# A retention layer in a twelve-phase decoder: gate product ahead of the root, the norm weight folded into the output weight, the output product one group later, two sequences in turn

## The chip, the cores and the metric

One core of a Trainium2 chip runs the whole program. The metric is the device time of one execution in microseconds (us). The kernel before took 4865.45 us as the median of three runs (4858.15 to 4870.6). TensorE (PE) multiplies matrices, VectorE (DVE) and ScalarE (ACT) work on rows and read PE's results from PSUM, GpSimd (POOL) works on data in SBUF, and SyncE (SP) issues DMAs.

## The reference

The program is a decoder of four layers with three parts each. Every part reads the normalised stream and adds its result to it. The change lies in one of the twelve, the retention part of the fourth layer (128 sequences of 64 rows, width 128, 4 heads, key width 32, value width 64):

```python
q, k = rotary(x @ Wq), rotary(x @ Wk)          # 4 heads of 32
q = q * Dk ** -0.5
v = x @ Wv                                     # 4 heads of 64
decay = where(n >= 0, gamma ** n, 0)           # n = row - column
scores = einsum('bhtd,bhsd->bhts', q, k) * decay
o = einsum('bhts,bhsd->bhtd', scores, v)
rms = sqrt(mean(o * o, axis=-1) + 1e-5)        # per row and head
o = o / rms * gn_weight                        # gn_weight has 64 entries
g = x @ Wg
return (o.reshape(b, t, 256) * g) @ Wo         # then x + this
```

## The kernel before, in words

The stream `x` (8192 rows of 128) stays in SBUF. The phases run one after the other with a barrier of all engines between them, so a phase's time adds to the total. `retention_phase` (names beginning with L3a) takes the rows in 16 groups of 4 tiles of 128 rows; a tile holds two sequences. `each_pair` writes groups 0, 1, 14 and 15 out and loops over the rest in pairs. Each engine has its own program for a group, in a fixed order, and waits for the others by semaphores: nothing is planned at run time.

For group g, PE first makes the four query and key products of group g+1 (`q_and_k`, line 1935). `weigh(g)` (line 1969) multiplies scores and values: 32 products of 64x64, one for each sequence half `b`, tile and head, where `b` chooses the upper or lower 64 partitions both of the operands and of the result. ACT copies the result to `o` (line 1913) and squares it (line 1914), and PE makes the gates (`gates`, line 1939 with `wg`). DVE sums the squares (line 2058), POOL takes the power -0.5 (line 1892), and DVE multiplies `o` by the root (line 2065), by the norm weight (line 2066) and by the gate (line 2068, semaphore `og`). Values, weighted sum and gates share the two PSUM banks of `ps_v`, so `values(g+1)` (line 1939 with `wv`) waits for `og`. DVE then applies the decay to the next scores (`decayed`, line 2041). PE transposes the gated rows (`turn_gated`, line 1984), ACT copies them (line 1921), PE multiplies by the output weight (`output`, line 1993), and DVE adds to `x` (line 2074). Beside that runs the norm of group g+2: `norm.stats` (lines 698 to 703), POOL (686, 688), `norm.rows` (712), `norm.turn` on PE (724), `norm.keep` on ACT (738). The transposed gated rows use the banks of the scores, and `q_and_k` of the next group but one waits for ACT to have copied them.

Every matrix product in float32 shows in the trace as two records, so 32 products are 64.

Of the kernel before, what the change touches and what calls it, by code (L numbers as in the profile page):

```python
# [17 lines left out]
ALU = mybir.AluOpType  # L18
# [3 lines left out]
P = 128  # L22
D = 128
B, SEQ = 128, 64
N = B * SEQ
TILES = N // P
TPG = 4
# [29 lines left out]
class Core:  # L57
# [15 lines left out]
    def sb(self, ctx, name, shape, dt=F32):  # L73
        return ctx.enter_context(self.nc.sbuf_tensor(name, shape, dt))
# [5 lines left out]
def bc(ap, axis, n):  # L80

    ap = ap.unsqueeze(axis)
    shape = list(ap.shape)
    shape[axis] = n
    return ap.to_broadcast(shape)
# [14 lines left out]
def first(g):  # L100
    return isinstance(g, int) and g == 0


def final(g):
    return isinstance(g, int) and g == GROUPS - 1
# [6 lines left out]
def has(g):  # L112

    return not (isinstance(g, int) and g >= GROUPS)
# [629 lines left out]
def sems(core, phase, names):  # L744
    return {n: core.nc.alloc_semaphore(f"{phase}_{n}") for n in names.split()}
# [1092 lines left out]
def retention_phase(core):  # L1838
# [6 lines left out]
    nc, dram, x, ident = core.nc, core.dram, core.x, core.ident  # L1845
    H, DK, DV = 4, 32, 64
    EPS = 1e-5
    s = sems(core, "L3a", "loaded qk rot v vc scores pT o sq ss root g og ogT ogTc y x step")
    ROT_STEPS, END_STEPS = 2, 4
    with ExitStack() as ctx:  # L1850
        sb = lambda n, shape: core.sb(ctx, f"L3a_{n}", shape)
        norm = Norm(core, ctx, "L3a", bufs=2)
        wqk = sb("wqk", [P, 4, D])
        wv, wg, wo = sb("wv", [P, H * DV]), sb("wg", [P, H * DV]), sb("wo", [P, 2, D])
        gnw = sb("gnw", [P, DV])
        turn = sb("turn", [P, 2, SEQ])
        decay = sb("decay", [P, H, SEQ])
        rot = sb("rot", [P, 2, 2, GT])
# [8 lines left out]
        ps_s = bank[:, 0:4, 0:TPG * SEQ]  # L1867
        ps_og = bank[:, 0:2, :]
        ps_y = bank[:, 6, :]
        LOADS = 8  # L1870
        with nc.Block("L3a") as block:
            @block.sync
            def _(sp):
                for dst, src in ((wqk[:, :, :], dram["L3_wqk"]), (wv[:, :], dram["L3_attn_Wv"]), (wg[:, :], dram["L3_attn_Wg"]),
                                 (wo[:, :, :], dram["L3_attn_Wo"].rearrange("(c p) d -> p c d", p=P)),
                                 (gnw[:, :], dram["L3_attn_gn_weight"].unsqueeze(0).to_broadcast([P, DV])),
                                 (turn[:, :, :], dram["c_turn"]), (decay[:, :, :], dram["c_decay"]), (expo[:, :], dram["c_expo"])):
                    sp.dma_start(dst, src).then_inc(s["loaded"], 16)

            @block.gpsimd  # L1880
            def _(pool):
# [14 lines left out]
            @block.scalar  # L1896
            def _(act):
                def values_in(m):
                    act.wait_ge(s["v"], m + 1)

                    act.wait_ge(s["o"], m)
                    nc.scalar.copy(v[:, :, :].rearrange("p t n -> p (t n)"), ps_v).then_inc(s["vc"], 1)

                def group(g, par):
                    if first(g):
                        norm.keep(act, 0, 0)
                        norm.keep(act, 1, 1)
                        values_in(0)
                    act.wait_ge(s["o"], g + 1)

                    act.wait_ge(s["og"], g)
                    act.wait_ge(s["ogT"], g)
                    nc.scalar.copy(o[:, :, :].rearrange("p t n -> p (t n)"), ps_v)
                    nc.scalar.activation(sq[:, :, :].rearrange("p t n -> p (t n)"), ps_v, ACT.Square).then_inc(s["sq"], 1)
                    if has(g + 2):
                        norm.keep(act, g + 2, par)
                    if has(g + 1):
                        values_in(g + 1)
                    act.wait_ge(s["ogT"], g + 1)
                    act.wait_ge(s["y"], g)  # L1920
                    nc.scalar.copy(ogT[:, :, :], ps_og).then_inc(s["ogTc"], 1)

                each_pair(act, group, 2)

            @block.tensor
            def _(pe):
# [15 lines left out]

                def values(m, par):

                    pe.wait_ge(s["og"], m)
                    by_tile(wv, par, s["v"])

                def scores(m):
# [11 lines left out]
                def weigh(g):  # L1960
                    pe.wait_ge(s["pT"], g + 1)
                    pe.wait_ge(s["vc"], g + 1)
                    pe.sem_inc(core.waited, 1)
                    for b in range(2):
                        r = slice(SEQ * b, SEQ * b + SEQ)
                        for t in range(TPG):
                            for h in range(H):
                                n = H * t + h
                                last = nc.tensor.matmul(ps_v[r, DV * n:DV * n + DV], pT[r, h, t, :], v[r, t, DV * h:DV * h + DV],
                                                        start=True, stop=True)  # L1970
                    last.then_inc(s["o"], 1)

                def gates(g, par):

                    pe.wait_ge(s["sq"], g + 1)
                    by_tile(wg, par, s["g"])
# [10 lines left out]
                def output(g):  # L1987
                    pe.wait_ge(s["ogTc"], g + 1)

                    pe.wait_ge(s["x"], g)  # L1990
                    for t in range(TPG):
                        for c in range(2):
                            last = nc.tensor.matmul(ps_y[:, P * t:P * t + P], ogT[:, c, P * t:P * t + P], wo[:, c, :],
                                                    start=(c == 0), stop=(c == 1))
                    last.then_inc(s["y"], 1)

                def group(g, par):
                    if first(g):
                        norm.turn(pe, 0, 0)
                        q_and_k(0, 0)  # L2000
                        norm.turn(pe, 1, 1)
                        values(0, 0)
                        scores(0)
                    if has(g + 1):
                        q_and_k(g + 1, 1 - par)
                    weigh(g)
                    gates(g, par)
                    if has(g + 1):
                        scores(g + 1)
                    if has(g + 2):  # L2010
                        norm.turn(pe, g + 2, par)
                    if has(g + 1):
                        values(g + 1, 1 - par)
                    turn_gated(g)
                    output(g)

                each_pair(pe, group, 2)

            @block.vector
            def _(dve):  # L2020
                dve.wait_ge(s["loaded"], 16 * LOADS)

                def rotate(m):
                    link = Chain(dve, s["step"], (ROT_STEPS + END_STEPS) * m - (0 if first(m) else END_STEPS), ROT_STEPS)
# [11 lines left out]
                def decayed(m):  # L2036
# [4 lines left out]
                        last = nc.vector.tensor_tensor(pT[:, h, :, :], ps_s[:, h, :].rearrange("p (t q) -> p t q", t=TPG), bc(decay[:, h, :], 1, TPG), ALU.mult)  # L2041
                    last.then_inc(s["pT"], 1)

                def group(g, par):
                    if first(g):
                        for n in range(2):
                            norm.stats(dve, n)
                            norm.rows(dve, n, n)
                        rotate(0)
                        decayed(0)  # L2050
                    if has(g + 2):
                        norm.stats(dve, g + 2)
                    if has(g + 1):
                        rotate(g + 1)
                    steps = (ROT_STEPS + END_STEPS) * g + ROT_STEPS * (2 if has(g + 1) else 1)
                    link = Chain(dve, s["step"], steps, END_STEPS)
                    dve.wait_ge(s["sq"], g + 1)
                    link(nc.vector.tensor_reduce(ss[:, 0, :], sq[:, :, :].rearrange("p t (h n) -> p (t h) n", h=H), AX.X, ALU.add))
                    nc.vector.tensor_scalar(ss[:, 1, :], ss[:, 0, :], 1.0 / DV, EPS, ALU.mult, ALU.add).then_inc(s["ss"], 1)
                    if has(g + 2):  # L2060
                        norm.rows(dve, g + 2, par)
                    dve.wait_ge(s["root"], g + 1)
                    o3 = o[:, :, :].rearrange("p t (h n) -> p (t h) n", h=H)
                    of = o[:, :, :].rearrange("p t n -> p (t n)")
                    link(nc.vector.tensor_tensor(o3, o3, bc(ss[:, 2, :], 2, DV), ALU.mult))
                    link(nc.vector.tensor_tensor(o3, o3, bc(gnw[:, :], 1, TPG * H), ALU.mult))
                    dve.wait_ge(s["g"], g + 1)
                    nc.vector.tensor_tensor(of, ps_v, of, ALU.mult).then_inc(s["og"], 1)
                    if has(g + 1):
                        decayed(g + 1)  # L2070
                    dve.wait_ge(s["y"], g + 1)
                    xg = x[:, bass.ds(g * TPG, TPG), :]
                    link(nc.vector.memset(norm.pace[:, :], 0.0))
                    nc.vector.tensor_tensor(xg, xg, ps_y.rearrange("p (t d) -> p t d", t=TPG), ALU.add).then_inc(s["x"], 1)
                    link.close()

                each_pair(dve, group, 2)
    retire(core, s)
# [1035 lines left out]
```

## Time and profile before

| what | value |
|---|---|
| median of 3 runs | 4865.45 us |
| profiled execution, time | 4880.38 us |
| its span | 4878.6 us |
| PE, DVE, POOL, ACT busy over the span | 73%, 62%, 41%, 39% |
| mean granted TensorE clock | 0.828 |
| the stage L3a, first load to barrier | 3550.4 to 3977.4 us |

The shares are means over twelve stages with different limits. The chain of work that the page follows back from the end covers only the last phase. What the changed stage is worth is therefore read in its own stretch, from the timeline: what ended last before each instruction.

### The profile page before, as it was taken

The numbers are of one execution on the slowest core, as the hardware profiler recorded it, in microseconds if no ns is written. First come the engines' busy times: TensorE is split into PE (matmuls) and PEld (weight loads), VectorE is DVE, ScalarE is ACT, GpSimd is POOL, SyncE is SP. The second block draws the span as 40 slices with busy tenths as digits, with TensorE's granted clock in tenths as the row PEclk, the third lists the DMA queues.
The fourth block names the chain that finished last, engine by engine and source line by source line (L and its number), as shares of the span: only waits on it lengthen the run. The fifth ranks groups of instructions, "written<-read, shape, count | busy, mean of one in ns | idle before, by whom it ended". The sixth has DMA issues, their size and how long they took to land. (4 is left out here: it accounts for less than half of the span.)

```text
span 4878.6 us, 118922 instructions
## 1 busy us (share of the span) xinstructions
PE 3566.5 (73%) x43656; PEld 2585.0 (53%) x43656; DVE 3015.9 (62%) x7797; ACT 1888.4 (39%) x3915; POOL 1995.7 (41%) x2077
## 2 busy tenths in 40 slices
PE   5797399809979797999895894205467769978985
PEld 4465288706646575666664663203245546655653
DVE  5797443449979742666664897982145549945433
ACT  2475044407857532333332772002111127723321
POOL 1486534468868521000000782107611123345435
PEclk9898599959989887999997996555578879957997
DMA  9200067610010000000001002203410000004662
GB/s 363 69 15 11 34 212 231 195 33 2 0 37 15 10 0 25 2 2 2 2 2 26 19 13 90 66 23 46 88 30 0 0 12 16 11 28 128 187 196 74
DMA packets 230451, 282.24 MB, mean 58 GB/s; under 512 B 44608, under 2 KB 172032, under 8 KB 229952
## 3 DMA queue, kind: packets, MB, share of 16 engines
q1 hardware_dynamic: 201088, 227.60, 15.5%
q0 software_dynamic: 28832, 44.15, 3.9%
q10 hardware_dynamic: 224, 6.29, 0.4%
q8 instruction: 205, 3.36, 0.3%
q14 instruction: 102, 0.84, 0.1%
HBM read 172.73 MB, written 105.22 MB: 57 GB/s over the span
## 5 line engine op out<-in xcount | busy, mean ns | idle before, releaser
L2194 POOL TENSOR_TENSOR L2a_rt<-L2a_mv,L2a_lift 128x4 f32<-128x4 f32 x16 | 3.2, 198 | 557.5 <-DVE L2a_mv L2451 557.5
L2464 DVE TENSOR_TENSOR L2a_act<-banks,L2a_sig 128x512 f32<-128x512 f32 x128 | 88.5, 691 | 227.6 <-ACT L2a_sig L2258 227.4
L1132 POOL DMA_INDIRECT sorted_rows<-L3f_xn,L3f_there x128 | 124.9, 976 | 156.6 <-DVE L3f_there L1452 110.6
L1132 POOL DMA_INDIRECT sorted_rows<-L0f_xn,L0f_there x128 | 124.9, 976 | 154.9 <-DVE L0f_there L1452 112.6
L2358 PEld LDWEIGHTS banks<-L2a_square,L2a_aT 128*128 128x128 f32 x1024 | 133.2, 196 | 82.8 <-ACT L2a_aT L2262 72.2
L1500 DVE TENSOR_TENSOR L0f_yo<-banks,L0f_wc 128x256 f32<-128x256 f32 x80 | 33.9, 424 | 205.8 <-PE banks L1349 205.6
L1349 PEld LDWEIGHTS banks<-L0f_wc,L0f_h 128*128 128x128 f32 x1280 | 155.4, 192 | 4.1
L1336 PE MATMUL banks<-L0f_xT,L0f_wc 128*128 128x256 f32 x640 | 156.0, 388 | 0.0
L1349 PE MATMUL banks<-L0f_wc,L0f_h 128*128 128x128 f32 x1280 | 155.6, 275 | 0.0
L2344 PE MATMUL banks<-L2a_fold,L2a_xrT 128*128 128x512 f32 x256 | 141.8, 637 | 14.7 <-issue 13.2
L1215 ACT ACTIVATE L0f_h<-banks,L0f_wc 128x256 f32<-128x256 f32 x320 | 132.0, 470 | 48.1 <-PE banks L1336 47.6
L2355 PE MATMUL banks<-L2a_fold,L2a_xrT 128*128 128x512 f32 x256 | 142.5, 639 | 7.8 <-DVE L2a_dh L2474 7.7
L1143 POOL DMA_INDIRECT L0f_yg<-sorted_rows,L0f_back x128 | 125.7, 982 | 49.1 <-issue 35.9
L2358 PE MATMUL banks<-L2a_square,L2a_aT 128*128 128x128 f32 x1024 | 145.3, 286 | 0.0
L1143 POOL DMA_INDIRECT L3f_yg<-sorted_rows,L3f_back x128 | 122.0, 953 | 49.0 <-issue 36.0
L269 POOL TENSOR_TENSOR L1a_sc<-L1a_sc,L1a_mx 128x1024 f32<-128x1024 f32 x64 | 121.8, 1903 | 49.3 <-DVE L1a_mx L571 48.6
L269 POOL TENSOR_TENSOR L2x_sc<-L2x_sc,L2x_mx 128x1024 f32<-128x1024 f32 x64 | 121.8, 1903 | 46.5 <-DVE L2x_mx L571 45.5
L269 POOL TENSOR_TENSOR L0x_sc<-L0x_sc,L0x_mx 128x1024 f32<-128x1024 f32 x64 | 121.9, 1904 | 45.5 <-DVE L0x_mx L571 45.0
L269 POOL TENSOR_TENSOR L1x_sc<-L1x_sc,L1x_mx 128x1024 f32<-128x1024 f32 x64 | 121.8, 1903 | 41.6 <-DVE L1x_mx L571 40.9
L1489 DVE TENSOR_TENSOR L3f_h<-banks,L3f_gs 128x384 f32<-128x384 f32 x80 | 44.4, 555 | 143.9 <-PE banks L1315 129.6
L1336 PEld LDWEIGHTS banks<-L0f_xT,L0f_wc 128*128 128x128 f32 x640 | 118.6, 196 | 13.6
L2819 POOL DMA_INDIRECT L2f_row<-L2f_rows,L2f_idx x64 | 63.2, 987 | 142.6 <-DVE L2f_idx L2921 123.4
(726 smaller groups left out, 11479.5 us busy)
## 6 DMA issues: line engine op xcount, KB each, us to landing
L0f_wc<-in_L_cat SPq DMA_DIRECT2D x80, 578.0 KB
sorted_rows<-zero SPq DMA_DIRECT2D x4, 10752.0 KB, 61.0
L3f_wc<-in_L3f_cat SPq DMA_DIRECT2D x80, 384.0 KB
L0f_rt<-sorted_rows SPq DMA_DIRECT2D x80, 128.0 KB
sorted_rows<-L0f_yo SPq DMA_DIRECT2D x80, 128.0 KB
L3f_rt<-sorted_rows SPq DMA_DIRECT2D x80, 128.0 KB
sorted_rows<-L3f_yo SPq DMA_DIRECT2D x80, 128.0 KB
L0x_kv<-in_ctxT SPq DMA_DIRECT2D x16, 256.0 KB
```

The source lines that it names most:

```text
L269: nc.gpsimd.tensor_tensor(out3, out3, bc(mx[:, t % TPG, :], 2, SEQ), ALU.subtract).then_inc(s["soft"], 1)
L1132: nc.gpsimd.indirect_dma_start(rows_d, bass.IndirectOffsetOnAxis(there[:, par, 2 * t + c:2 * t + c + 1], 0), norm.xns[par][:, t, :], None) ...
L1143: nc.gpsimd.indirect_dma_start(yg[:, par, t, c, :], None, rows_d, bass.IndirectOffsetOnAxis(back[:, par, 2 * t + c:2 * t + c + 1], 0)).the ...
L1215: last = nc.scalar.activation(h[:, q, ST * f:ST * f + ST], ps_up[q][b][:, ST * (f % 2):ST * (f % 2) + ST], ACT.Relu, bias=wc[:, i % PER, F ...
L1336: last = nc.tensor.matmul(ps_up[q][b][:, ST * (f % 2):ST * (f % 2) + ST], wc[:, n, P * f:P * f + P], xT[:, q, :], start=True, stop=True)
L1349: last = nc.tensor.matmul(ps_y[q][:, P * a:P * a + P], h[:, q, ST * f + P * a:ST * f + P * a + P], wc[:, n, UPW + P * f:UPW + P * f + P], ...
L1489: V.tensor_tensor(h[:, q, :], ps_up[q][1][:, 0:WIDE], gs[:, q, :], ALU.mult).then_inc(s["h"], 1)
L2344: mm(b_hid, xrT[:, t, :], fold[:, 0, HH * half:HH * half + HH, :].rearrange("p h d -> p (h d)"), start=True, stop=True).then_inc(s["hid"], 1)
L2355: mm(b_da, xrT[:, t, :], fold[:, 1, HH * half:HH * half + HH, :].rearrange("p h d -> p (h d)"), start=True, stop=False)
L2358: last = mm(b_da[:, D * j:D * j + D], aT[:, t, HH * half + j, :], square[:, :], start=False, stop=(j == HH - 1))
L2464: V.tensor_tensor(a, b_hid, sig[:, half, :], ALU.mult).then_inc(s["act"], 1)
L2819: nc.gpsimd.indirect_dma_start(row[:, e % DEPTH, :], None, rows_d, bass.IndirectOffsetOnAxis(idx[:, e:e + 1], 0)).then_inc(s[f"got{e % DEP ...
```

## The change

The norm weight is the same for every row, so it is multiplied into the rows of the output weight `wo` once, at the start (as a column `gnw`, loaded twice, once per half of the partitions); the multiplication of `o` in each group goes. The product with the gate comes ahead of the one with the root; after it a new semaphore `free` lets `values(g+1)` overwrite `ps_v`. `output(g-1)` and its addition to `x` stand in group g. `weigh` takes the two sequence halves in turn. `norm.rows` goes ahead of the sum of squares, `norm.turn` and `norm.keep` behind the transposed gated rows.

```diff
-                                 (gnw[:, :], dram["L3_attn_gn_weight"].unsqueeze(0).to_broadcast([P, DV])),
+                                 (gnw[0:DV, :], dram["L3_attn_gn_weight"].unsqueeze(1)),
+                                 (gnw[DV:P, :], dram["L3_attn_gn_weight"].unsqueeze(1)),
...
-                    act.wait_ge(s["og"], g)
                     act.wait_ge(s["ogT"], g)
...
-                    if has(g + 2):
-                        norm.keep(act, g + 2, par)
                     if has(g + 1):
                         values_in(g + 1)
                     act.wait_ge(s["ogT"], g + 1)
                     act.wait_ge(s["y"], g)
                     nc.scalar.copy(ogT[:, :, :], ps_og).then_inc(s["ogTc"], 1)
+                    if has(g + 2):
+                        norm.keep(act, g + 2, par)
...
-                    pe.wait_ge(s["og"], m)
+                    pe.wait_ge(s["free"], m)
                     by_tile(wv, par, s["v"])
...
-                    for b in range(2):
-                        r = slice(SEQ * b, SEQ * b + SEQ)
-                        for t in range(TPG):
-                            for h in range(H):
+                    for t in range(TPG):
+                        for h in range(H):
+
+                            for b in range(2):
+                                r = slice(SEQ * b, SEQ * b + SEQ)
                                 n = H * t + h
                                 last = nc.tensor.matmul(ps_v[r, DV * n:DV * n + DV], pT[r, h, t, :], v[r, t, DV * h:DV * h + DV],
...
                     weigh(g)
+                    if not first(g):
+                        output(g - 1)
                     gates(g, par)
                     if has(g + 1):
                         scores(g + 1)
+                        values(g + 1, 1 - par)
+                    turn_gated(g)
                     if has(g + 2):
                         norm.turn(pe, g + 2, par)
-                    if has(g + 1):
-                        values(g + 1, 1 - par)
-                    turn_gated(g)
-                    output(g)
+                    if final(g):
+                        output(g)
...
+                nc.vector.tensor_scalar(wo[:, :, :], wo[:, :, :], gnw[:, 0:1], None, ALU.mult).then_inc(s["wo"], 1)
...
+                def added(g, link):
+                    dve.wait_ge(s["y"], g + 1)
+                    xg = x[:, bass.ds(g * TPG, TPG), :]
+                    if link is not None:
+                        link(nc.vector.memset(norm.pace[:, :], 0.0))
+                    nc.vector.tensor_tensor(xg, xg, ps_y.rearrange("p (t d) -> p t d", t=TPG), ALU.add).then_inc(s["x"], 1)
...
-                    if has(g + 2):
-                        norm.rows(dve, g + 2, par)
-                    dve.wait_ge(s["root"], g + 1)
+                    if first(g):
+                        link(nc.vector.memset(norm.pace[:, :], 0.0))
+                    else:
+                        added(g - 1, link)
...
-                    link(nc.vector.tensor_tensor(o3, o3, bc(ss[:, 2, :], 2, DV), ALU.mult))
-                    link(nc.vector.tensor_tensor(o3, o3, bc(gnw[:, :], 1, TPG * H), ALU.mult))
                     dve.wait_ge(s["g"], g + 1)
-                    nc.vector.tensor_tensor(of, ps_v, of, ALU.mult).then_inc(s["og"], 1)
+                    nc.vector.tensor_tensor(of, ps_v, of, ALU.mult).then_inc(s["free"], 1)
+                    dve.wait_ge(s["root"], g + 1)
+                    dve.wait_ge(s["free"], g + 1)
+                    nc.vector.tensor_tensor(o3, o3, bc(ss[:, 2, :], 2, DV), ALU.mult).then_inc(s["og"], 1)
                     if has(g + 1):
                         decayed(g + 1)
```

PE's order for group 1 (written out ahead of the loop), before: query and key products (`L3a_wqk`), weighing (`L3a_v,L3a_pT`), gates (`L3a_wg`), scores (`L3a_rot`), norm transposes (`L3a_xn`), values (`L3a_wv`), gated transposes (`L3a_o`), output (`L3a_wo`).

```order
L1935 MATMUL banks<-L3a_xnT,L3a_wqk 128x512 x4
L1969 MATMUL banks<-L3a_v,L3a_pT 64x64 x32
L1939 MATMUL banks<-L3a_wg,L3a_xnT 128x256 x4
L1956 MATMUL banks<-L3a_rot 64x64 x32
L724 MATMUL banks<-ident,L3a_xn 128x128 x4
L1939 MATMUL banks<-L3a_wv,L3a_xnT 128x256 x4
L1984 MATMUL banks<-ident,L3a_o 128x128 x8
L1993 MATMUL banks<-L3a_wo,L3a_ogT 128x128 x8
```

PE's order for the same group in the changed kernel:

```order
L1935 MATMUL banks<-L3a_xnT,L3a_wqk 128x512 x4
L1970 MATMUL banks<-L3a_v,L3a_pT 64x64 x32
L1995 MATMUL banks<-L3a_wo,L3a_ogT 128x128 x8
L1939 MATMUL banks<-L3a_wg,L3a_xnT 128x256 x4
L1956 MATMUL banks<-L3a_rot 64x64 x32
L1939 MATMUL banks<-L3a_wv,L3a_xnT 128x256 x4
L1985 MATMUL banks<-ident,L3a_o 128x128 x8
L724 MATMUL banks<-ident,L3a_xn 128x128 x4
```

The output product, now of the group before, stands between weighing and gates, and the norm transposes come last.

DVE's order for group 1 from the rotation's end on, before: squares summed (`L3a_sq`) and scaled, norm rows (`L3a_xn`), three products on `L3a_o`, decay, addition to `x`.

```order
L2058 TENSOR_REDUCE L3a_ss<-L3a_sq 128x16
L2059 TENSOR_SCALAR L3a_ss<-L3a_ss 128x16
L712 TENSOR_SCALAR L3a_xn<-x_resident,L3a_mv,L3a_rstd 128x128 x4
L2065 TENSOR_TENSOR L3a_o<-L3a_o,L3a_ss 128x1024
L2066 TENSOR_TENSOR L3a_o<-L3a_o,L3a_gnw 128x1024
L2068 TENSOR_TENSOR L3a_o<-banks,L3a_o 128x1024
L2041 TENSOR_TENSOR L3a_pT<-banks,L3a_decay 128x256 x4
L2073 MEMSET L3a_pace 128x1
L2074 TENSOR_TENSOR x_resident<-x_resident,banks 128x512
```

And in the changed kernel:

```order
L712 TENSOR_SCALAR L3a_xn<-x_resident,L3a_mv,L3a_rstd 128x128 x4
L2072 TENSOR_REDUCE L3a_ss<-L3a_sq 128x16
L2073 TENSOR_SCALAR L3a_ss<-L3a_ss 128x16
L2053 MEMSET L3a_pace 128x1
L2054 TENSOR_TENSOR x_resident<-x_resident,banks 128x512
L2082 TENSOR_TENSOR L3a_o<-banks,L3a_o 128x1024
L2085 TENSOR_TENSOR L3a_o<-L3a_o,L3a_ss 128x1024
L2046 TENSOR_TENSOR L3a_pT<-banks,L3a_decay 128x256 x4
```

The norm rows moved ahead of the sum, the addition to `x` to where they were, the gate product (`L3a_o<-banks`) ahead of the root product, and one product is gone.

## Rows read from the trace of the kernel before

**Rows 1.** The page's first line: the span.

```profile
span 4878.6 us, 118922 instructions
```

**Rows 2.** Stage L3a by stretch: us, busy PE PEld DVE ACT POOL, clock, DMA, GB/s.

```profile
3550.40:3977.40 427.00, 306.81 (x2880) 229.27 (x2880) 210.70 (x480) 71.98 (x80) 66.47 (x50) 0.82 0.01 2
```

**Rows 3.** Timeline of one group: start, length, engine, line, tiles, [idle before].

```profile
3725.59 3.60 PE L1935 MATMUL banks<-L3a_xnT,L3a_wqk 128*128 128x512 f32 x8
...
3729.11 3.76 PE L1969 MATMUL banks<-L3a_v,L3a_pT 64*64 64x64 f32 x64
...
3733.04 1.01 ACT L1913 COPY L3a_o<-banks 128x1024 f32<-128x1024 f32 x1 [9.40 <-PE banks L1969]
...
3735.01 1.22 DVE L2058 TENSOR_REDUCE L3a_ss<-L3a_sq 128x16 f32<-128x1024 f32 x1 [3.22 <-ACT L3a_sq L1914]
...
3735.03 2.63 PE L1939 MATMUL banks<-L3a_wg,L3a_xnT 128*128 128x256 f32 x8 [2.16 <-ACT L3a_sq L1914]
...
3736.37 1.11 DVE L712 TENSOR_SCALAR L3a_xn<-x_resident,L3a_mv,L3a_rstd 128x128 f32 x4
3736.52 2.95 POOL L1892 TENSOR_TENSOR L3a_ss<-L3a_ss,L3a_expo 128x16 f32<-128x16 f32 x1 [7.18 <-DVE L3a_ss L2059]
...
3738.81 1.05 PE L724 MATMUL banks<-ident,L3a_xn 128*128 128x128 f32 x4
3739.50 1.23 DVE L2065 TENSOR_TENSOR L3a_o<-L3a_o,L3a_ss 128x1024 f32<-128x1024 f32 x1 [2.02 <-POOL L3a_ss L1892]
...
3742.02 1.22 DVE L2068 TENSOR_TENSOR L3a_o<-banks,L3a_o 128x1024 f32<-128x1024 f32 x1
3743.16 1.41 DVE L2041 TENSOR_TENSOR L3a_pT<-banks,L3a_decay 128x256 f32<-128x256 f32 x4
...
3743.30 3.56 PE L1939 MATMUL banks<-L3a_wv,L3a_xnT 128*128 128x256 f32 x8 [3.44 <-DVE L3a_o L2068]
...
3746.69 1.04 PE L1984 MATMUL banks<-ident,L3a_o 128*128 128x128 f32 x8
3746.89 1.01 ACT L1902 COPY L3a_v<-banks 128x1024 f32<-128x1024 f32 x1 [6.41 <-PE banks L1939]
3747.80 1.02 ACT L1921 COPY L3a_ogT<-banks 128x1024 f32<-128x1024 f32 x1
...
3748.87 2.05 PE L1993 MATMUL banks<-L3a_wo,L3a_ogT 128*128 128x128 f32 x16 [1.14 <-ACT L3a_ogT L1921]
...
3750.76 3.60 PE L1935 MATMUL banks<-L3a_xnT,L3a_wqk 128*128 128x512 f32 x8
```

**Rows 4.** Instructions of one line (the copy of `o`): count, ns, first and last start.

```profile
L1913 ACT COPY L3a_o<-banks x16: 1012/1012/1012, 3579.1 to 3959.4; 128x1024 f32<-128x1024 f32 x16
```

**Rows 5.** Timeline, PE: alternating tiles of the array in an earlier phase.

```profile
79.25 0.69 PE L852 MATMUL banks<-L0a_xnT,L0a_yT 128*64 128x64 f32 x16
...
82.37 0.67 PE L874 MATMUL banks<-L0a_v,L0a_pT 64*64 64x128 f32 x16
```

**Rows 6.** Instructions of one line (the weighing), min/median/max ns of one record.

```profile
L1969 PE MATMUL banks<-L3a_v,L3a_pT x1024: 218/218/268, 3575.3 to 3959.1; 64*64 64x64 f32 x171
```

**Rows 7.** Timeline, PE: the stage's first values and scores.

```profile
3567.45 1.89 PE L1939 MATMUL banks<-L3a_wv,L3a_xnT 128*128 128x256 f32 x8
...
3569.28 0.91 PE L1956 MATMUL banks<-L3a_rot 32*64 32x64 f32 x64
```

**Rows 8.** A stretch of the group in rows 3; columns as in rows 2.

```profile
3736.60:3739.60 3.00, 3.00 (x71) 2.16 (x69) 0.98 (x5) 0.00 (x0) 2.87 (x1) 0.50 0.00 0
```

**Rows 9.** Timeline: the stage's loads, first norm copy and first weight loads of line 1935.

```profile
3553.26 0.43 SPq L1878 DMA_DIRECT2D L3a_decay<-in_c_decay  x1
...
3560.79 0.58 ACT L738 COPY L3a_xnT<-banks 128x512 f32<-128x512 f32 x1 [55.38 <-PE banks L724]
...
3563.30 0.33 PEld L1935 LDWEIGHTS banks<-L3a_xnT,L3a_wqk 128*128 128x128 f32 x1 [0.52 <-issue]
...
3564.15 0.33 PEld L1935 LDWEIGHTS banks<-L3a_xnT,L3a_wqk 128*128 128x128 f32 x1 [0.52 <-issue]
```

More of the change, by code:

```diff
@@ L1847, in retention_phase @@
     EPS = 1e-5
-    s = sems(core, "L3a", "loaded qk rot v vc scores pT o sq ss root g og ogT ogTc y x step")
-    ROT_STEPS, END_STEPS = 2, 4
+    s = sems(core, "L3a", "loaded wo qk rot v vc scores pT o sq ss root g free og ogT ogTc y x step")
+    ROT_STEPS, END_STEPS = 2, 2
     with ExitStack() as ctx:
@@ L1854, in retention_phase @@
         wv, wg, wo = sb("wv", [P, H * DV]), sb("wg", [P, H * DV]), sb("wo", [P, 2, D])
-        gnw = sb("gnw", [P, DV])
+        gnw = sb("gnw", [P, 1])
         turn = sb("turn", [P, 2, SEQ])
@@ L1869, in retention_phase @@
         ps_y = bank[:, 6, :]
-        LOADS = 8
+        LOADS = 9
         with nc.Block("L3a") as block:
@@ L1875, in _ @@
                                  (wo[:, :, :], dram["L3_attn_Wo"].rearrange("(c p) d -> p c d", p=P)),
-                                 (gnw[:, :], dram["L3_attn_gn_weight"].unsqueeze(0).to_broadcast([P, DV])),
+                                 (gnw[0:DV, :], dram["L3_attn_gn_weight"].unsqueeze(1)),
+                                 (gnw[DV:P, :], dram["L3_attn_gn_weight"].unsqueeze(1)),
                                  (turn[:, :, :], dram["c_turn"]), (decay[:, :, :], dram["c_decay"]), (expo[:, :], dram["c_expo"])):
-                    sp.dma_start(dst, src).then_inc(s["loaded"], 16)
+                    sp.dma_start(dst, src, allow_slow_non_contiguous=True).then_inc(s["loaded"], 16)
             @block.gpsimd
@@ L1988, in output @@
                     pe.wait_ge(s["ogTc"], g + 1)
+                    pe.wait_ge(s["wo"], 1)
                     pe.wait_ge(s["x"], g)
@@ L2054, in group @@
                         rotate(g + 1)
+                    if has(g + 2):
+                        norm.rows(dve, g + 2, par)
                     steps = (ROT_STEPS + END_STEPS) * g + ROT_STEPS * (2 if has(g + 1) else 1)
@@ L2059, in group @@
                     nc.vector.tensor_scalar(ss[:, 1, :], ss[:, 0, :], 1.0 / DV, EPS, ALU.mult, ALU.add).then_inc(s["ss"], 1)
-                    if has(g + 2):
-                        norm.rows(dve, g + 2, par)
-                    dve.wait_ge(s["root"], g + 1)
+                    if first(g):
+                        link(nc.vector.memset(norm.pace[:, :], 0.0))
+                    else:
+                        added(g - 1, link)
                     o3 = o[:, :, :].rearrange("p t (h n) -> p (t h) n", h=H)
                     of = o[:, :, :].rearrange("p t n -> p (t n)")
-                    link(nc.vector.tensor_tensor(o3, o3, bc(ss[:, 2, :], 2, DV), ALU.mult))
-                    link(nc.vector.tensor_tensor(o3, o3, bc(gnw[:, :], 1, TPG * H), ALU.mult))
                     dve.wait_ge(s["g"], g + 1)
-                    nc.vector.tensor_tensor(of, ps_v, of, ALU.mult).then_inc(s["og"], 1)
+                    nc.vector.tensor_tensor(of, ps_v, of, ALU.mult).then_inc(s["free"], 1)
+                    dve.wait_ge(s["root"], g + 1)
+                    dve.wait_ge(s["free"], g + 1)
+                    nc.vector.tensor_tensor(o3, o3, bc(ss[:, 2, :], 2, DV), ALU.mult).then_inc(s["og"], 1)
                     if has(g + 1):
                         decayed(g + 1)
[L2071 to L2074, printed above, removed]
                     link.close()
+                    if final(g):
+                        added(g, None)
                 each_pair(dve, group, 2)
```

## The prediction, made before the changed kernel ran

> **What bounds the kernel now.** The phases follow one another behind barriers, so only the stage L3a can gain or lose. I read the page's span first [rows 1], then the stage by stretch: 427.0 us, with PE busy for 306.8 and DVE for 210.7 [rows 2]. Neither is full, so the stage is a chain of waits and not one engine. The timeline of one group shows it [rows 3]: hardly two engines on the path work at once. From one start of the query and key products (3725.59) to the next (3750.76) the group takes 25.17 us, link by link: query and key products until weighing starts 3.52; weighing until ACT copies 3.93; copy and square 1.97; sum and scaling until POOL starts 1.51; POOL's power until DVE goes on 2.98; three products until values start 3.80; values until the gated transposes 3.39; these until the copy 1.11; the copy until the output product 1.07; the output product until the next group 1.89. Each is the difference of two starts in rows 3. The idle times in brackets confirm the links: PE waits 2.16 for the square and 3.44 for the third product, DVE 2.02 for POOL. Over the stage, the copies of `o` start from 3579.1 to 3959.4 [rows 4]: 380.3 us for 15 intervals, of which the last has no query and key products. So the mean group takes (380.3 + 3.5) / 15 = 25.6; the 0.4 over the group shown I leave as it is.
>
> **The change part by part, in us of one group.**
>
> *Weighing.* No instruction goes, but the upper and the lower half now alternate. Today 64 records take 3.76, with 0.218 for one [rows 3, 6]: a pitch of (3.76 - 0.22) / 63 = 0.056. The trace has no weighing in the new order, so I bound the pitch from its neighbours. Alternating two column halves, 16 records of 64 columns take 0.69 [rows 5], a pitch of 0.031; four 64x64 tiles in turn take 0.67 with twice the columns; four row strips in turn, 64 records in 0.91, reach 0.014 [rows 7]. No gain at all is 0.056; a full wait for each record is 0.218. I take 0.031, the nearest form: 0.22 + 63 x 0.031 = 2.17, a gain of 1.59.
>
> *Output product one group later.* Its 1.89 leaves the end of the chain. It now stands on PE between weighing and gates, where PE sits idle for 2.16 while ACT copies and squares [rows 3]. Cover: 0.27 to spare. Without that cover it would cost up to 1.89. Behind it in PE's queue stand the gates, which wait for the square anyway. The addition to `x` moves on DVE into POOL's 2.98; the nearest product, twice as wide, takes 1.22 [rows 3], so it ends by about 3737.7 on that group's scale, as the gates do.
>
> *Gate product first, norm weight gone.* Of three products behind the root one remains on the path. The gate product starts at 3737.7 at the latest (gates 3735.03 + 2.63) and ends by 3739.0, ahead of POOL at 3739.47. With gates at their rate in the stage's first values, 1.83 from start to start [rows 7], there is more room; with gates a microsecond slower, 0.5 would show. Values wait for that product only, so they start near 3739.0 rather than 3743.30 and end between 3740.8 (1.83 long) and 3742.4 (3.39). The transposes need the root product and the decay, which both follow POOL on DVE: 3739.50, then the decay 1.14 later (3743.16 - 3742.02), 1.41 long, and 0.06 until PE goes on (3743.30 against the product's end at 3743.24): 2.61 after the root product starts, at 3742.1. So that is late next, and the values at their slow rate are only 0.3 behind it. The stretch from root to transposes falls from 3.80 + 3.39 = 7.19 to 2.61, a gain of 4.58.
>
> *Norm rows, transposes and copy moved.* The rows (1.11) go ahead of the sum, where DVE idles for 3.22 today; the faster weighing leaves 1.63, enough. The norm transposes (1.05) fall beside ACT's copy of the gated rows (1.02). But ACT's copy of them now stands last: the next group waits for the gated copy, 0.91 from start to start as in the pair 3746.89 and 3747.80, then 0.58 [rows 9] and 0.06, together 1.55. Today copy and output product take 1.07 + 1.89 = 2.96. Gain 1.41, with the output product's removal in it.
>
> *Beginning and end.* One load issue more, 0.43, and the output weight's scaling on DVE, twice 128x128 columns at 1.11 / 4 [rows 3, 9] = 0.56: a loss of 0.99, both ahead of the first group. Loads of single numbers are not in these rows; three other loads are issued behind them, and I cost their landing at nothing, with up to 3 us left in the range. At the end one root product is followed at once by the transposes instead of two more: 3742.02 - 3739.50 = 2.52 gained.
>
> **The sum.** Per group 1.59 + 4.58 + 1.41 = 7.58, from 25.17 to 17.59. Of the 15 intervals 14 gain that: 106.1. The last has neither query products nor a norm copy: 25.17 - 3.52 = 21.65 becomes 17.59 - 3.52 - 0.64 = 13.43, a gain of 8.2. The first weighing gains 1.6, the end 2.5, the beginning loses 1.0. Together 117.4. Against the profiled execution's 4880.38 us (its span is 4878.6, rows 1) this is 4763; that execution lies 14.9 above the median of the runs, 4865.45, so I forecast 4748 for the median. The likeliest case's own range is 4733 to 4765.
>
> **The rivals.**
>
> *The halves do not overlap.* The row halves write the same PSUM bank in turn, on different partitions. Nowhere in this trace do two row tiles share a bank in neighbouring records: the scores give each row strip its bank, and the four-tile row in rows 5 gives each row half its own. What overlapped there were column halves in one bank. If the pitch stays 0.056, 16 x 1.59 = 25 is lost: 4773. For it: the form is new. Against: the halves touch no common partition. The Trainium skill, TensorEngine Tiling (Array Packing), section Restrictions and Gotchas, states this rule outright: different row tiles write to different banks and cannot use one bank at the same time. By that rule the weighing keeps its 3.76 and the sum is this rival's; no run here shows it.
>
> *The clock falls where transposes stand alone.* The stretch behind PE's 2.16 of idling was granted 0.50, 1.2 of 2.4 GHz [rows 8]. In the new order PE waits up to 1.3 ahead of the gated transposes (3740.8 to 3742.1), and then 1.1 ahead of the query products. If these then ran at the pitch of the first ones, 0.85 from weight load to weight load [rows 9], eight take 6.8 rather than 3.52: 3.3 a group, 49 over 15 groups (4797), 25 in half of them (4773). For it: rows 8. Against: PE's idle times in a group, 2.16, 3.44 and 1.14 among them, shrink to none over 1.5, and the query products ran at the full rate after the present 1.14.
>
> *Slower than before: a full wait for each weighing record.* If the shared bank makes each record wait for the one ahead, the pitch becomes 0.218: 64 x 0.218 = 13.95 rather than 2.17, 16 x 11.8 = 188 lost, 4937. It decides from a pitch of 0.031 + 117 / (63 x 16) = 0.147 on. For it: nothing in rows shows such a wait. Against: the pitches in rows 5 and 7.
>
> *No change.* Only if the output product or POOL's power grew to fill the gap; the power takes 2.95 beside DVE's norm rows, and would have to take 10. Hardly.
>
> **How the numbers follow.** Forecast 0.68; no overlap 0.18; half clock 0.08; full waits 0.04; no change 0.02. The range from 4728 (the pitch 0.014 of rows 7 gains 17 more, with 3 us of scatter) to 4797 (all query products at half clock, or no overlap with half of them) leaves out a slower kernel and any surprise beyond. A difference of 0.3%, 15 us, is about what a measurement of this kernel can tell from no change. Faster by more: 0.68 + 0.18 + 0.08 = 0.94; the same 0.02; slower 0.04.
>
> **What would show it.** In the profile after: weighing about 2.2 long for its 64 records; the output product directly behind it and over before the gates; the gate product ending before POOL's power; the gated transposes released by DVE's decay, not by values; query products about 0.65 behind the start of the norm's copy; copies of `o` starting 17.6 to 18 apart. The forecast is wrong if weighing stays near 3.8, if the query products take over 4, or if POOL's power is no longer what DVE waits for ahead of the root product.

## The result, and the profile after

The changed kernel takes 4736.18 us (median of 4 runs, 4734.68 to 4738.82) against 4864.29 for the kernel before on the same chip: a ratio of 0.9737 (95% interval 0.972 to 0.9754), 128 us less. The forecast was 4748, with a range of 4728 to 4797.

The page of the profile after begins, where [rows 1] had the span before:

```profile
span 4735.0 us, 118872 instructions
```

The stage L3a by stretch, from its first load to the first load of the next phase (columns as in rows 2):

```profile
3539.76:3841.45 301.69, 229.63 (x2880) 166.31 (x2880) 191.28 (x465) 71.40 (x80) 65.90 (x50) 0.96 0.01 3
```

Against 427.0 in [rows 2], which end 0.8 ahead of the next phase's first load: from load to load the stage before took 427.8, so it lost 126.1. The two profiled executions differ by 143.6. The other 17.5 lie outside the stage; 10.7 of them are ahead of its first load (3550.45 before, 3539.76 after) in code that the change does not touch, and in the profiles of the experiments below that load falls anywhere between 3537 and 3556. The stage is therefore the sharper measure, and the medians (128 us) agree with it. The granted clock of the stage rose from 0.82 to 0.96 while PE worked 77 us less: 229.6 of 306.8.

One group of the timeline after (start, length, engine, line, tiles, [idle before]), which answers to [rows 3]:

```profile
3684.27 3.70 PE L1935 MATMUL banks<-L3a_xnT,L3a_wqk 128*128 128x512 f32 x8 [1.15 <-ACT L3a_xnT L738]
...
3687.90 2.08 PE L1970 MATMUL banks<-L3a_v,L3a_pT 64*64 64x64 f32 x64
...
3689.91 2.05 PE L1995 MATMUL banks<-L3a_wo,L3a_ogT 128*128 128x128 f32 x16
3690.03 1.01 ACT L1913 COPY L3a_o<-banks 128x1024 f32<-128x1024 f32 x1 [5.81 <-PE banks L1970]
...
3692.00 1.22 DVE L2072 TENSOR_REDUCE L3a_ss<-L3a_sq 128x16 f32<-128x1024 f32 x1 [1.34 <-ACT L3a_sq L1914]
...
3692.02 1.99 PE L1939 MATMUL banks<-L3a_wg,L3a_xnT 128*128 128x256 f32 x8
...
3693.51 2.90 POOL L1893 TENSOR_TENSOR L3a_ss<-L3a_ss,L3a_expo 128x16 f32<-128x16 f32 x1 [9.42 <-DVE L3a_ss L2073]
...
3694.21 1.22 DVE L2082 TENSOR_TENSOR L3a_o<-banks,L3a_o 128x1024 f32<-128x1024 f32 x1
...
3695.48 1.99 PE L1939 MATMUL banks<-L3a_wv,L3a_xnT 128*128 128x256 f32 x8 [0.62 <-DVE L3a_o L2082]
3696.44 1.22 DVE L2085 TENSOR_TENSOR L3a_o<-L3a_o,L3a_ss 128x1024 f32<-128x1024 f32 x1 [1.02 <-POOL L3a_ss L1893]
...
3697.58 1.41 DVE L2046 TENSOR_TENSOR L3a_pT<-banks,L3a_decay 128x256 f32<-128x256 f32 x4
...
3699.05 1.10 PE L1985 MATMUL banks<-ident,L3a_o 128*128 128x128 f32 x8 [1.58 <-DVE L3a_pT L2046]
...
3700.18 1.01 ACT L1919 COPY L3a_ogT<-banks 128x1024 f32<-128x1024 f32 x1 [1.66 <-PE banks L1985]
...
3701.09 0.59 ACT L738 COPY L3a_xnT<-banks 128x512 f32<-128x512 f32 x1
...
3701.91 3.69 PE L1935 MATMUL banks<-L3a_xnT,L3a_wqk 128*128 128x512 f32 x8 [1.33 <-ACT L3a_xnT L738]
```

The reader is to see who is named in the brackets. The gates (3692.02) no longer wait for the square with an idle PE: the output product fills that time. The transposes (3699.05) wait for the decay, not for the values. The query products wait for the norm's copy.

The copies of `o`, where [rows 4] ran from 3579.1 to 3959.4:

```profile
L1913 ACT COPY L3a_o<-banks x16: 1012/1012/1012, 3567.0 to 3825.2; 128x1024 f32<-128x1024 f32 x16
```

That is 258.2 us for 15 intervals instead of 380.3. The starts of the single copies show more than their ends. In the kernel before the intervals alternate between about 25.05 and 26.18 (the last, without query products, is 21.62); after, between 17.46 and 17.71 (the last 12.23). I use the mean of the third to the fourteenth interval as *the pace*: 25.61 before, 17.56 after. It is free of the start, of the end and of everything outside the stage, and it repeats: a second profile of the changed kernel has the same intervals to 0.02 from the second on. Its stage took 303.1 instead of 301.7: the first copy of `o` came 1.0 later after the first load, and the first interval was 0.4 longer.

### The profile page after: what moved, and what is told of

Its sections match the earlier page's. It is cut to its first block and busy times, and to the rows that moved or that the text cites. A ratio compares the mean times of both kernels' runs of the same rounds, so it can differ in the third digit from the quotient of the medians.

```text
span 4735.0 us, 118872 instructions
## 1 busy us (share of the span) xinstructions
PE 3490.7 (74%) x43656; PEld 2519.8 (53%) x43656; DVE 2994.0 (63%) x7782; ACT 1887.6 (40%) x3915; POOL 1996.2 (42%) x2077
```

## The experiments

Each kernel below changes the one named in its heading. The stage is taken from load to load, the pace from the starts of the copies of `o` as above.

| kernel | median, us | ratio to before (95%) | stage, us | pace, us |
|---|---|---|---|---|
| before | 4864.3 | 1 | 427.8 | 25.61 |
| changed | 4736.2 | 0.9737 (0.972 to 0.9754) | 301.7 | 17.56 |
| before, weighing alternates | 4842.8 | 0.994 (0.992 to 0.996) | 401.3 | 23.90 |
| changed, weighing in the old order | 4771.5 | 0.9794 (0.9774 to 0.9813) | 332.6 | 19.24 |
| changed, output product in its group | 4760.5 | 0.9772 (0.9752 to 0.9792) | 323.4 | 18.79 |
| changed, both of these undone | 4792.4 | 0.9839 (0.9821 to 0.9858) | 355.4 | 20.46 |
| changed, norm weight per group | 4744.5 | 0.9753 (0.9728 to 0.9778) | 306.1 | 17.86 |
| changed, decay first | 4714.5 | 0.9692 (0.9664 to 0.972) | 284.7 | 16.53 |
| changed, norm's copy first | 4727.9 | 0.9715 (0.9689 to 0.9741) | 297.1 | 17.04 |
| changed, both first | 4715.2 | 0.9689 (0.9663 to 0.9715) | 280.2 | 16.01 |
| changed, power on 4 of 16 | 4723.5 | 0.969 (0.9668 to 0.9711) | 286.6 | 16.66 |

### The alternation alone, on the kernel before

```diff
-                    for b in range(2):
-                        r = slice(SEQ * b, SEQ * b + SEQ)
-                        for t in range(TPG):
-                            for h in range(H):
+                    for t in range(TPG):
+                        for h in range(H):
+                            for b in range(2):
+                                r = slice(SEQ * b, SEQ * b + SEQ)
```

> The kernel before with one edit: the weighing takes the two sequence halves in turn. Theory (the weighing lies wholly on the path of each of the 16 groups, and two halves that share a PSUM bank overlap): 64 records in 2.1 us instead of 3.76, 16 x 1.68 = 27 us less, 4837 us against 4864. Rival (row halves in one bank gain only because something else in the changed kernel makes room, or the weighing is partly hidden in the old order): 4850 to 4864, the weighing near 3.8 long or the time behind it as much longer.

Measured: pace 25.61 to 23.90, 1.71 less; stage 26.5 less; median 4842.8. PE's timeline of that kernel:

```profile
3748.48 2.08 PE L1970 MATMUL banks<-L3a_v,L3a_pT 64*64 64x64 f32 x64
```

(2.08 - 0.22) / 63 gives a pitch of 0.030, against 0.056 in [rows 3, 6]. The theory holds and the rival falls: the overlap needs none of the other edits. The median's 4842.8 is 6 above the 4837 expected, inside the scatter of its runs (4836.3 to 4853.2); stage and pace fit the theory. The intervals no longer alternate by 1.1: they are 23.82 and 23.97 in turn. The last part of this document comes back to that.

### The alternation undone, in the changed kernel

The same edit the other way round.

> The changed kernel with the old order of the weighing (lower half first, then upper). Theory (still on the path, the output product behind it still in ACT's shadow): 16 x 1.68 = 27 us more than the changed kernel, 4763. Rival (the longer weighing is partly hidden behind what now runs beside it): 4736 to 4750. Rival (the longer weighing also pushes the norm rows on DVE into the sum's way, or brings the half clock back): above 4770.

Measured: pace 19.24, 1.68 more, as the theory has it. The stage grew by 30.9 rather than 27 and the median by 35, to 4771.5, past the 4770 of the second rival. The single intervals place the surplus. From the third to the fourteenth there is none: they alternate between 19.13 and about 19.4. At the start, the first copy of `o` comes 29.9 after the first load instead of 27.2; the slower weighing explains 1.7 of that, and the first query products, 6.51 long instead of 5.44, the rest. The first interval is 2.5 longer. Most of the surplus is in the last interval: 16.67 instead of 12.23, that is 4.4 more where 1.7 was due. The weighing in it took 6.53, where it takes 3.76 in all fifteen other groups, at half clock (columns of the second line as in rows 2):

```profile
3856.01 6.53 PE L1969 MATMUL banks<-L3a_v,L3a_pT 64*64 64x64 f32 x64
```

```profile
3856.30:3862.50 6.20, 6.20 (x64) 6.08 (x62) 0.00 (x0) 0.83 (x1) 0.00 (x0) 0.50 0.00 0
```

So of the second rival's two reasons the norm rows are not it, and the half clock is, in the first and the last group but not in the steady ones. PE had been idle for 1.78 ahead of the transposes just before that weighing; the changed kernel idles there for 1.78 too and keeps the full clock. What decides between the two I did not test.

### The output product back in its own group

```diff
                     weigh(g)
-                    if not first(g):
-                        output(g - 1)
...
-                    if final(g):
-                        output(g)
+                    output(g)
```

The addition to `x` goes back behind the decay as well.

> The changed kernel with the output product and the addition to x in their own group again (behind the norm transposes). Theory (the product's 1.89 returns to the path, but the norm's copy of 0.64 that stands last now runs beside it): 1.89 + 0.06 - 0.64 = 1.3 a group, about 19 us over 14 or 15 groups, 4755. Rival (the whole 1.89 returns): 28 us, 4764. Rival (nothing, because something else holds the next group): 4736.

Measured: pace 18.79, 1.23 more; stage 21.7 more; median 4760.5. The theory's 1.3 is met within 0.1. Of the 21.7, 17.2 lie in the fourteen intervals with query products and 4.7 in the last, where the output product took 3.58 instead of 2.05, part of it at half clock. The rival with the whole 1.89 (a pace of 19.5) and the one with nothing fall. The timeline shows why it is not the whole:

```profile
3701.06 1.01 ACT L1919 COPY L3a_ogT<-banks 128x1024 f32<-128x1024 f32 x1 [1.80 <-PE banks L1985]
3701.97 0.59 ACT L738 COPY L3a_xnT<-banks 128x512 f32<-128x512 f32 x1
...
3702.13 2.05 PE L1995 MATMUL banks<-L3a_wo,L3a_ogT 128*128 128x128 f32 x16 [0.67 <-ACT L3a_ogT L1919]
...
3704.01 3.60 PE L1935 MATMUL banks<-L3a_xnT,L3a_wqk 128*128 128x512 f32 x8
```

The norm's copy (3701.97) now lies beside the output product; the query products follow it without a wait.

### Both undone

> The changed kernel without the alternation and without the later output product: what is left is the gate product first, the norm weight in the output weight, and the moved norm steps. Theory (the parts add): 4736 + 27 + 19 = 4782, that is 82 us under the kernel before. Rival (the parts share a cost: with the longer group PE idles more, the granted clock falls again and the mean group is 0.4 us longer than a group at full clock): 4788 or more, with a mean granted clock of the stage near 0.82 rather than 0.95.

Measured: pace 20.46, which is 2.90 above the changed kernel; the two parts alone gave 1.68 + 1.23 = 2.91. In the pace the parts add. The stage, 355.4, is 53.7 above, and the two alone 30.9 + 21.7 = 52.6, but the theory had only 27 + 19 = 46. The median of 4792 lies above 4788, as the rival said. Its reason is not there in the steady groups: the stage's granted clock is 0.93, and the pace has no surplus. It is there in the last interval, which took 21.75 instead of 12.23, 9.5 more where 2.9 was due; its weighing ran for 6.72 at a granted clock of 0.50. What is left of the change in this kernel, the order of the products, the norm weight and the moved norm steps, makes 25.61 - 20.46 = 5.15 of the gain.

### The norm weight per group again, in POOL's shadow

```diff
                     nc.vector.tensor_tensor(of, ps_v, of, ALU.mult).then_inc(s["free"], 1)
-                    dve.wait_ge(s["root"], g + 1)
                     dve.wait_ge(s["free"], g + 1)
+                    nc.vector.tensor_tensor(o3, o3, bc(gnw[:, :], 1, TPG * H), ALU.mult).then_inc(s["gn"], 1)
+                    dve.wait_ge(s["gn"], g + 1)
+                    dve.wait_ge(s["root"], g + 1)
```

The load of the norm weight is as in the kernel before again, and the scaling of the output weight goes.

> The changed kernel with the norm weight multiplied into o in every group again, but between the gate product and the root product, where DVE waits about 1.0 us for POOL. Theory (only what exceeds that wait counts: 1.26 + 0.06 - 1.0 = 0.3 a group): 16 x 0.3 = 5 us more, stage 306 to 307 us against 301.7, about 4741. Rival (the multiplication counts in full wherever it stands, since DVE works on the path): 16 x 1.26 = 20 us, stage 322, about 4756.

Measured: pace 17.86, 0.30 more; stage 306.1; median 4744.5. DVE in that kernel:

```profile
3698.73 1.22 DVE L2079 TENSOR_TENSOR L3a_o<-banks,L3a_o 128x1024 f32<-128x1024 f32 x1
3699.98 1.22 DVE L2081 TENSOR_TENSOR L3a_o<-L3a_o,L3a_gnw 128x1024 f32<-128x1024 f32 x1
3701.24 1.23 DVE L2084 TENSOR_TENSOR L3a_o<-L3a_o,L3a_ss 128x1024 f32<-128x1024 f32 x1
```

Where the changed kernel shows "1.02 <-POOL" ahead of the root product (3696.44 above), no wait is left: the multiplication of 1.26 fills it, and the group grows by 0.30. So once the gate product stands ahead of the root, folding the norm weight into the output weight is worth 0.30 a group and not 1.26. That the three products fell to one on the path is mostly the order's work.

### Decay first, norm's copy first, and both

```diff
-                    dve.wait_ge(s["root"], g + 1)
-                    dve.wait_ge(s["free"], g + 1)
-                    nc.vector.tensor_tensor(o3, o3, bc(ss[:, 2, :], 2, DV), ALU.mult).then_inc(s["og"], 1)
                     if has(g + 1):
                         decayed(g + 1)
+                    dve.wait_ge(s["root"], g + 1)
+                    dve.wait_ge(s["free"], g + 1)
+                    nc.vector.tensor_tensor(o3, o3, bc(ss[:, 2, :], 2, DV), ALU.mult).then_inc(s["og"], 1)
```

> The changed kernel with the decay of the next scores ahead of the root product on DVE, in the wait for POOL. Theory (what is late is DVE's queue behind POOL: the gated transposes start about 0.9 earlier, when the root product ends): 15 x 0.9 = 13 us less, stage 288, about 4722. Rival (ACT's copy of the values, or PE's values, is only just behind and takes its place): 0 to 5 us less, stage 297 to 302.

Measured: pace 16.53, 1.03 less; stage 284.7; median 4714.5. The root product follows the decay without a wait, and the transposes wait for it:

```profile
3685.33 1.41 DVE L2046 TENSOR_TENSOR L3a_pT<-banks,L3a_decay 128x256 f32<-128x256 f32 x4
...
3686.66 1.22 DVE L2087 TENSOR_TENSOR L3a_o<-L3a_o,L3a_ss 128x1024 f32<-128x1024 f32 x1
...
3688.00 1.09 PE L1985 MATMUL banks<-ident,L3a_o 128*128 128x128 f32 x8 [0.54 <-DVE L3a_o L2087]
```

The second edit puts the norm's transposes and copy ahead of the gated ones again:

```diff
-                    turn_gated(g)
                     if has(g + 2):
                         norm.turn(pe, g + 2, par)
+                    turn_gated(g)
...
+                    if has(g + 2):
+                        norm.keep(act, g + 2, par)
                     act.wait_ge(s["ogT"], g + 1)
                     act.wait_ge(s["y"], g)
                     nc.scalar.copy(ogT[:, :, :], ps_og).then_inc(s["ogTc"], 1)
-                    if has(g + 2):
-                        norm.keep(act, g + 2, par)
```

> The changed kernel with the norm transposes and the norm's copy ahead of the gated ones again, as in the kernel before. Theory (PE idles 1.5 and ACT about 1.6 ahead of the gated transposes, so both fit there, and the 0.65 of the copy leaves the end of the group): 14 x 0.65 to 0.8 = 9 to 11 us less, stage 291 to 293, about 4726. Rival (the norm transposes then delay the gated ones, or the copy delays ACT's values): no gain or a loss, stage 300 to 306.

Measured: pace 17.04, 0.52 less, a little under the 0.65 expected; stage 297.1, only 4.6 less, short of the 9 to 11 of the theory. The second interval took 18.82 instead of 17.04: the query products in it ran for 5.40 instead of 3.70, and the granted clock over that interval was 0.91. The first interval and the time ahead of it were longer too, by 0.3 and 0.6 than in the changed kernel.

> The changed kernel with both edits: decay ahead of the root product, norm transposes and copy ahead of the gated ones. Theory (the two links are one behind the other, so the gains add): 22 to 24 us less, stage 278 to 280, about 4713. Rival (with the gated transposes earlier, the norm's copy no longer fits ahead of them on ACT, or values end too late): no better than the better one of the two alone.

Measured: pace 16.01, 1.55 less, the sum of 1.03 and 0.52; stage 280.2; median 4715.2, no lower than the 4714.5 of the decay alone. The pace adds as the theory has it; the medians do not show it. The version was timed again beside the changed kernel:

> The version with the decay ahead of the root product and the norm's copy ahead of the gated one, timed again in more rounds beside the changed kernel on the same chip. Its stage took 280.2 us against 284.7 with the decay alone and 301.7 in the changed kernel. Theory (the stage decides): 20 us under the changed kernel, ratio to the kernel before 0.969. Rival (part of it is given back after the stage): less than 15 us under it.

> The changed kernel itself, timed beside the version with both further edits on the same chip, and a second profile of it. Theory: 4736 us, its stage again 301 to 303 us. Rival (the profile of the changed kernel caught a lucky stage): a stage off by more than 3 us.

The version with both took 4715.95 us (ratio to before 0.9679, 0.9662 to 0.9696), the changed kernel 4742.48 (0.9736, 0.9721 to 0.9752): 27 us apart where 20 were expected, with stages of 279.7 and 303.1, 23.4 apart. So nothing is given back after the stage, and the first profile of the changed kernel was within 1.4 of the second. The version with both beats the kernel before and the changed kernel, but its medians are not clear of those with the decay alone.

### POOL's power shortened

> The changed kernel with POOL's power on 4 of the 16 numbers of a row; the root product uses the roots of the first tile for all four tiles, so the scaling of three tiles is left out of the computation. Theory (DVE waits 1.0 for POOL ahead of the root product, and would then be held by its own gate product): the power takes about 1.05 instead of 2.90, and 16 x 1.0 = 16 us go, stage 286, about 4720. Rival (POOL alone sets that end): 16 x 1.85 = 30 us, stage 272, 4706. Rival (POOL is off the path): stage 302.

```diff
-                    nc.gpsimd.tensor_tensor(ss[:, 2, :], ss[:, 1, :], expo[:, :], ALU.pow).then_inc(s["root"], 1)
+                    nc.gpsimd.tensor_tensor(ss[:, 2, 0:H], ss[:, 1, 0:H], expo[:, 0:H], ALU.pow).then_inc(s["root"], 1)
```

The root product reads these four roots for every tile; it is 1.22 long as before.

Measured: pace 16.66, 0.90 less; stage 286.6, 15.1 less; median 4723.5. The power took a third:

```profile
L1893 POOL TENSOR_TENSOR L3a_ss<-L3a_ss,L3a_expo x16: 1006/1007/1007, 3575.8 to 3820.2; 128x4 f32<-128x4 f32 x16
```

Of the 1.89 that POOL saved, 0.90 arrived, nearly the 1.02 that DVE had waited; then its own gate product held the root product. POOL was on the path by that much and no more.

## Why the prediction was right or wrong

- *Weighing.* Forecast pitch 0.031 and 2.17 long; measured 0.030 and 2.08. The gain of 1.59 was 1.71 alone and 1.68 in the changed kernel. The rivals "no overlap" and "a full wait" fell. Here row halves that write different partitions of one bank overlap as freely as column halves did in [rows 5]. The Trainium skill (TensorEngine Tiling (Array Packing), Restrictions and Gotchas) says that different row tiles cannot access one PSUM bank at the same time; by that rule the weighing would have kept its 3.76, so here it does not hold, and the measurement decides. The runs do not show what happens where row tiles write the same partitions.
- *Output product later.* It fills PE's idle time, as forecast: it is issued at 3689.91 and the gates start 0.02 behind the sum that the square releases. Undoing it costs 1.23, where the forecast booked 1.41 together with the norm's copy. That copy does stand last, as forecast; taking it away from there gave 0.52 of the 0.64 booked for it.
- *Products.* From root product to transposes 2.61 was forecast; it is 3699.05 - 3696.44 = 2.61. That the decay would be what is late next is shown by the bracket at 3699.05 and by the run with the decay first.
- *The group's sum.* 17.59 was forecast for a group; the pace is 17.56. That it is so close is partly luck, as misses of single links cancel. In the group shown, the query products took 3.63 until the weighing instead of 3.52, the weighing 2.13 until the copy instead of 2.34, and from the gated copy to the next query products it took 1.73 instead of 1.55. Every second group has 1.55 there; that is most of the 0.25 by which the intervals still alternate, and its cause was not tested.
- *The 0.4 left as it is.* This is the term that was mis-sized. The forecast set the shown group's 25.17 against the mean of 25.6 and let the difference stand in the new kernel too; it is gone there. The first fourteen intervals took 358.6 before and 246.0 after, 112.6 less where 106.1 was forecast: 6.5 us more. In the kernel before, every second group is 1.1 longer, and 0.84 of that lies at the transposes of the gated rows. In the long group they start at 3720.68 and the copy behind them at 3722.63, 1.95 later; in [rows 3] it is 1.11. By stretch in the kernel before, the long group's values and transposes, then the same of rows 3:

```profile
3717.10:3720.60 3.50, 3.49 (x8) 2.73 (x9) 1.28 (x4) 0.00 (x0) 0.00 (x0) 0.50 0.00 0
3720.70:3722.60 1.90, 1.90 (x9) 1.49 (x7) 0.00 (x0) 1.01 (x1) 0.00 (x0) 0.50 0.00 0
3743.60:3745.60 2.00, 2.00 (x6) 1.54 (x6) 0.97 (x3) 0.00 (x0) 0.00 (x0) 0.50 0.00 0
3746.70:3747.70 1.00, 1.00 (x9) 0.79 (x7) 0.00 (x0) 0.81 (x1) 0.00 (x0) 1.00 0.00 0
```

At the transposes the clock stood at 0.50, 1.2 GHz, in the long group and at 1.00, 2.4 GHz, in the other. PE had been idle ahead of the values in both, for 3.14 and 3.44 us, and its clock was low under the values of both; in one group it was back by the transposes, in the other not. In the changed kernel that idle time is 0.62, and the transposes take 1.06 to 1.10 in all groups but the last. One record of them (min/median/max in ns), before and after:

```profile
L1984 PE MATMUL banks<-ident,L3a_o x128: 272/346/477, 3592.9 to 3971.2; 128*128 128x128 f32 x128
```

```profile
L1985 PE MATMUL banks<-ident,L3a_o x128: 272/273/473, 3576.1 to 3834.5; 128*128 128x128 f32 x128
```

Two of the experiments show which part of the change took the loss away. With the alternation alone, PE idles 4.83 ahead of the values; the intervals are nearly alike, but the loss is still there, spread over all groups: from transposes to copy it takes 1.37 to 1.42 in each steady one, where 1.11 is the time at full clock. With both undone, that is with the new order and the slow weighing, PE idles 0.47 there, the time is 1.13 in each steady group, and the clock stays at 1.00. So the new order removed it, and not the shorter weighing. The transposes of these two kernels:

```profile
L1985 PE MATMUL banks<-ident,L3a_o x128: 272/305/474, 3596.4 to 3950.0; 128*128 128x128 f32 x128
```

```profile
L1984 PE MATMUL banks<-ident,L3a_o x128: 272/273/359, 3584.2 to 3892.7; 128*128 128x128 f32 x128
```

- *The last interval.* Forecast 13.43, measured 12.23. The forecast let the weighing of group 15 wait for ACT's copy of the gated rows; it needs neither that copy nor its banks and follows the transposes directly (3822.10 and 3823.10). That is another 1.2.
- *Beginning and end.* From the first load to the first copy of `o` 28.70 became 27.19: 1.5 gained where 0.6 was forecast. That is as much luck as forecast: in the second profile it was 28.18, 0.5 gained, and the first query products took 6.42 instead of 5.44. The two loads of single numbers took 1.16 to issue where one took 0.47, but DVE starts only 0.22 later after the first load (6.05 against 5.83), and the scaling of the output weight holds DVE 0.27 rather than 0.56. From the last copy to the next phase 18.85 became 16.23, 2.6 gained, with 2.52 forecast.
- *The clock rival.* In the steady intervals the query products took 3.60 to 3.70 in every kernel tried. The rival's mechanism exists elsewhere. Single slow intervals come at the start of the stage, as with the norm's copy first, and the last weighing ran wholly or in part at half clock in three of the experiments (6.53, 6.72, and 3.33 with the norm weight per group); the last interval was then up to 6.6 us longer than due (both undone). In the kernel with the output product in its own group the gates of every second group ran in part at half clock (2.6 to 2.7 instead of 1.99), but the gate product was still over before POOL, and the pace shows nothing of it. In the changed kernel's steady groups the sign was the other way: the clock gave time back.

Together 6.5 + 1.2 + 0.9 + 0.1 = 8.7, by which the stage gained more than forecast (126.1 against 117.4).

## What to carry to other kernels

Read a stage's chain as starts of successive links in one group, but compare that group with its neighbours: a regular alternation is a term of its own, and where it comes with a clock that is low behind an idle stretch, an order that closes this stretch can take it away as well. Look at the first and the last group by themselves: the half clock showed there when the steady groups had none. A removed instruction is worth only what it exceeds the wait behind it: the fold of the norm weight was worth 0.30 of its 1.26 once the order had changed, and the shortened power 0.90 of 1.89. Edits that shorten successive links of one chain added in the pace (1.68 + 1.23 against 2.90; 1.03 + 0.52 against 1.55), so each can be forecast and tested by itself.

## What the runs showed of the hardware that was not expected

The regular alternation of the groups in the kernel before (25.05 and 26.18), with the clock at 0.50 under the transposes of every second one, was not foreseen; nor was the half clock under the last weighing (6.53 and 6.72 for what takes 3.76 elsewhere).

Products of 64x64 whose row halves and column halves both alternate, and which write one PSUM bank on different partitions, run at a pitch of 0.030 instead of 0.056 in both kernels. That figure was forecast, but from column halves only. POOL's power costs 1.007 on 4 numbers per partition and 2.90 on 16, on average 0.16 for each number between these two sizes.
